# Pair features: the low-half subtraction on POOL in place of DVE, with the product scaled by ACT first

### What is the reference?

```python
diff = q[:, :, :, None, :] - k[:, :, None, :, :]
s = jnp.where(near0, R, jnp.sin(R * safe) / safe)      # safe: diff, or 1 where it is near 0
score = jnp.prod(s, axis=-1)
a4 = score ** 4
attn = a4 / (jnp.sum(a4, axis=-1, keepdims=True) + EPS)
out = jnp.einsum('bhqk,bhkd->bhqd', attn, v)
```

### What does the change do?

ACT scales the float32 product in place and then copies it to the float16 high half. POOL, in unit 2 of the three, subtracts the high half from the scaled product; DVE does so no more. Before the first step POOL subtracts a tile after it has multiplied the next one. The even powers on POOL move from units 2, 15, 19 and 24 of a step to units 1, 16, 19 and 25.

```diff
-EVENS = {2: (1, 1), 15: (2, 0), 19: (2, 1), 24: (3, 0)}
+EVENS = {1: (1, 1), 16: (2, 0), 19: (2, 1), 25: (3, 0)}
...
-                        nc.scalar.activation(part[:, slot, 0, :], uu[:, slot, :], ACT.Copy, scale=GSCALE).then_inc(high, 1)
+                        nc.scalar.activation(uu[:, slot, :], uu[:, slot, :], ACT.Copy, scale=GSCALE).then_inc(lifted, 1)
+                        act.wait_ge(lifted, TILES * g + tile + 1)
+                        nc.scalar.activation(part[:, slot, 0, :], uu[:, slot, :], ACT.Copy).then_inc(high, 1)
...
-                    def split_rest(g, tile):
-
-                        slot = tile % SLOTS
-                        dve.wait_ge(high, TILES * g + tile + 1)
-                        nc.vector.scalar_tensor_tensor(part[:, slot, 1, :], uu[:, slot, :], GSCALE, part[:, slot, 0, :],
-                                                       ALU.mult, ALU.subtract).then_inc(rest, 1)
-
...
-                                if c == 5 and w % EVERY == 1:
-                                    split_rest(j + 1, w // EVERY)
...
+                    def split_rest(g, tile):
+
+                        slot = tile % SLOTS
+                        pool.wait_ge(high, TILES * g + tile + 1)
+                        nc.gpsimd.tensor_tensor(part[:, slot, 1, :], uu[:, slot, :], part[:, slot, 0, :], ALU.subtract).then_inc(rest, 1)
+
...
                     for tile in range(TILES):
                         multiply(0, tile)
+                        if tile > 0:
+                            split_rest(0, tile - 1)
+                    split_rest(0, TILES - 1)
...
                             if w % EVERY == 0:
                                 multiply(j + 1, w // EVERY)
                             join(STEP * j + w + 1, w + 1)
+                            if w % EVERY == 2:
+                                split_rest(j + 1, w // EVERY)
                             if w in EVENS:
```

More of the change, by code:

```diff
@@ L582, in fast_attention @@
         out_stored = [sem("f_out_stored0"), sem("f_out_stored1")]
-        multiplied, high, rest, evened = sem("f_multiplied"), sem("f_high"), sem("f_rest"), sem("f_evened")
+        multiplied, lifted, high, rest, evened = sem("f_multiplied"), sem("f_lifted"), sem("f_high"), sem("f_rest"), sem("f_evened")
         chain_filled, exponent_filled, first_filled, last_filled = (sem("f_chain_filled"), sem("f_exponent_filled"),
@@ L966, in _ @@
                             exponent_job(0, 0, side, i)
-                    for tile in range(TILES):
-                        split_rest(0, tile)
                     exponent_job(1, 1, 0, 0)
```

### What does the profiler show before the change?

How to read it: one execution, slowest core, us unless ns; L and a number is a source line. 1 busy time by engine, 2 the same in 40 slices (tenths; PEclk the granted TensorE clock), 3 DMA queues, 4 the chain that set the end, 5 groups by cost and what they waited for, 6 DMA issues and landing times. The chain is left out here.

```text
span 7520.7 us, 98927 instructions
## 1 busy us (share of the span) xinstructions
PE 5556.8 (74%) x25873; PEld 2344.8 (31%) x25873; DVE 5993.3 (80%) x6424; ACT 4372.4 (58%) x5647; POOL 4668.3 (62%) x2209
## 2 busy tenths in 40 slices
PE   1102028888888888888888888888888888886877
PEld 1101013333333333333333333333333333332555
DVE  4234139999999999989999999999899999996444
ACT  3224126667666676666666666676666666664111
POOL 1122137777777787777777777777777777774000
PEclk6555569999999999999999999999999999997666
DMA  6776755555555555555555555555555555554010
GB/s 147 176 190 164 207 160 152 157 160 165 164 158 158 157 161 160 158 156 163 160 162 164 166 163 164 158 166 161 160 160 160 159 158 162 163 160 132 20 29 22
DMA packets 303806, 1140.45 MB, mean 152 GB/s; under 512 B 36941, under 2 KB 67892, under 8 KB 288756
## 3 DMA queue, kind: packets, MB, share of 16 engines
q1 hardware_dynamic: 303220, 1133.75, 51.4%
HBM read 797.41 MB, written 343.39 MB: 152 GB/s over the span
## 5 line engine op out<-in xcount | busy, mean ns | idle before, releaser
L757 PE MATMUL f_slots<-f_wq,f_wk 108*128 108x384 f16 x13828 | 3108.9, 337 | 575.7 <-DVE f_prod L983 244.3
L983 DVE SCALAR_TENSOR_TENSOR f_prod<-f_slots,f_prod 128x768 f32<-128x768 f32 x2592 | 2458.9, 949 | 263.9 <-PE f_slots L757 230.4
L983 DVE SCALAR_TENSOR_TENSOR f_expo<-f_slots,f_expo 128x768 f32<-128x768 f32 x2592 | 2455.5, 947 | 138.7 <-PE f_slots L757 67.8
L1017 POOL TENSOR_TENSOR f_expo<-f_expo,f_last 128x768 f32<-128x768 f32 x865 | 1596.3, 1845 | 1237.4 <-ACT f_last L876 1237.4
L757 PEld LDWEIGHTS f_slots<-f_wq,f_wk 108*128 108x128 f16 x13828 | 1075.3, 99 | 2778.6 <-DVE f_expo L983 978.5
L1023 POOL TENSOR_TENSOR f_prod<-f_prod,f_expo 128x768 f32<-128x768 f32 x864 | 1826.1, 2114 | 28.3 <-issue 22.4
L876 ACT ACTIVATE f_last<-f_slots 128x768 f32<-128x768 f32 x865 | 699.4, 809 | 811.9 <-PE f_slots L757 811.8
L748 PE MATMUL f_slots<-f_ex 98*128 98x384 f16 x5190 | 1044.9, 339 | 113.1 <-ACT f_last L876 56.4
L869 ACT ACTIVATE f_prod<-f_slots 128x768 f32<-128x768 f32 x865 | 701.8, 811 | 693.5 <-PE f_slots L757 691.2
L883 ACT ACTIVATE f_pow<-f_prod,f_r 128x768 f32<-128x768 f32 x864 | 803.4, 930 | 137.9 <-POOL f_prod L1023 137.9
L774 PE MATMUL f_av_ps<-f_pow,f_vv 128*17 128x384 f32 x3456 | 745.9, 511 | 138.9 <-ACT f_pow L887 137.6
(11 more groups left out here) (131 smaller groups left out, 3125.5 us busy)
## 6 DMA issues: line engine op xcount, KB each, us to landing
f_wq<-s_feat SPq DMA_DIRECT2D x195, 648.0 KB
f_wk<-s_feat SPq DMA_DIRECT2D x195, 648.0 KB
s_feat<-f_part SPq DMA_DIRECT2D x396, 288.0 KB, 5.2
f_uu<-s_qtrig SPq DMA_DIRECT2D x301, 216.0 KB
f_vb<-s_qtrig SPq DMA_DIRECT2D x301, 216.0 KB
f_uu<-s_ktrig SPq DMA_DIRECT2D x297, 216.0 KB
f_vb<-s_ktrig SPq DMA_DIRECT2D x297, 216.0 KB
f_odd<-s_qpows SPq DMA_DIRECT2D x66, 576.0 KB
```

What stands on the lines that cost most here:

```text
L757: mm = nc.tensor.matmul(slots[:, slot, k, 0:QC], wk[:, par, pair, kt], wq[:, par, pair, q], start=True, stop=True)
L983: nc.vector.scalar_tensor_tensor(limb, slots[:, CHAIN_SLOTS[c % 2], :, 0:QC], GNORM, limb, ALU.mult, ALU.mult).then_inc(chained, 1)
L1017: nc.gpsimd.tensor_tensor(expo[:, w % RING], expo[:, w % RING], last[:], ALU.mult).then_inc(joined, 1)
```

### How long did it take before?

| | before |
|---|---|
| median of three runs | 7513.35 us |
| the profiled execution's own time | 7522.49 us |
| its span | 7520.7 us |
| PE busy | 5556.8 us (74%) |
| DVE busy | 5993.3 us (80%) |
| ACT busy | 4372.4 us (58%) |
| POOL busy | 4668.3 us (62%) |
| POOL join, 128x768 | x865, mean 1845 ns |
| POOL complete, 128x768 | x864, mean 2114 ns |
| ACT high half, 128x1152 | x297, mean 1155 ns |
| POOL even powers, 128x1152 | x131, mean 2911 ns |

### Did it help?

New time over old: 1.0508, so slower.

The changed kernel takes 7898.18 us (median of four runs, 7868.87 to 7915.54): 1.0508 times the kernel before, 95% interval 1.0473 to 1.0543. It is slower by 5.1%, outside the range given.

The account below looks back on a forecast made before the run. DVE was taken to set the pace at 20.1 us a group, then POOL's order at 19.8: about 80 us gained, less 50 us for the values' load and 15 us at the start, giving 7500 us, range 7290 to 7630.

Parts of the forecast that it names:

- DVE's relief: Attention, DVE: the change takes the 2.14 us subtraction off DVE in each group, 617 us over 288 groups.
- The ring over POOL: Attention: POOL's subtraction, complete, multiply and next join, 9.0 us in a row, hold DVE's next second multiply; 19.8 us a group.
- 4.8 plus the 0.3 added for even powers: Third unit of a group: copy and join end 4.8 us after the second multiply; even powers add 0.3 us on average.
- 19.8 against 20.1, so about 80 us gained: Attention: a group of three units takes 19.8 us in place of 20.1, about 80 us gained over 288 groups.
- 17.0 + 2.14: Attention before the change, DVE per group: three units of 5.66 us make 17.0, and the subtraction adds 2.14 us.
- ACT's second pass "fits into its idle time": Attention, ACT: the added second pass fits into ACT's idle time; no cost was set down.
- The late load: Low half ready some 6 us later, so SP issues the values' load later; 50 us more of PE waiting.
- The start: Before the first step: POOL has nine subtractions more, partly behind transfers, 15 us.
- The strongest way to the other side: The 6 us of lateness reach PE in nearly every step, 160 us; with the weak gain about 7610 us.

### Why was the prediction wrong?

The main cause of the 385 us: the order of POOL's queue makes DVE, and PE behind it, wait once in nearly every group of three units (280 of 288), and PE's clock falls right after that wait. With the same operations on each engine and only POOL's queue reordered (subtraction one unit earlier, even powers in other units), the changed kernel went from 7898 to 7680 us, and with ACT's second pass left out of both, from 7910 to 7495 us, where the kernel before took 7514 to 7550 us beside them. With the subtraction alone moved one unit earlier the wait for the join was gone, and the time stayed at 7921 us: seven of nine groups became shorter, but two, in which PE waited 139 us for even powers that now stood behind the subtraction, grew by as much. So it is the order of POOL's queue as a whole that costs.

- **DVE's relief: roughly right in size, and it did not count.** It was said that 617 us of work would leave DVE. In the attention DVE's busy time fell from 5368 to 4859 us, 509 us. Its idle time grew by 876 us in return: between 1100 and 6950 us it stood 387 us more at POOL's join and 423 us more at PE's fills.
- **The ring over POOL: right in mechanism, and near in its total.** The prediction said that POOL's subtraction, complete, multiply and join in a row, 9.0 us, would hold DVE's next second multiply, and put a group at 19.8 us. The groups in which the clock never fell took 19.9 us on average; those are only 34, but with 16 unread matmuls put where PE stood idle, which held the clock up, 174 of them took 19.7. In part two errors cancelled. In these kernels DVE's second multiply started 8.65 us after the subtraction, not 9.0. From the second multiply of the third unit to the next subtraction it was 5.4 to 5.5 us, not 4.8 plus the 0.3 added for even powers, a figure that no row gives.
- **The step that failed: "19.8 against 20.1, so about 80 us gained".** The 20.1 us was the attention's length over its groups, and that average held groups with a fallen clock. Without them a group took 19.2 us before (175 of 287 groups), near the 17.0 + 2.14 of DVE's own work; the rest of the 20.1 had been put down to waits and exponent jobs. So 19.8 was already a loss of some 0.6 us a group, about 170 us (19.7 measured with the clock held up would be 140 us). A sum built from a stretch at full clock was compared with a mean over both clock levels.
- **The clock was left out, and it turned against the change.** The prediction had no term for it. Before, PE was at the lower of its two levels for 462 us of the attention; after, for 1376 us, the granted clock going from 0.96 to 0.89. It fell behind the new wait: in 280 of the 288 groups PE stood idle for about 1.6 to 2.4 us for the second multiply of the group's second unit (unit 1 of the three), and 252 of the 259 falls began between that multiply and the next unit's. With 16 unread matmuls put into that gap the granted clock came back to 0.95 and the kernel took 7814 us in place of 7898, though the wait for the join stayed at 460 us. The ordinary units won 254 us, and 155 us of it were lost at the boundaries between heads. So of the 385 us, 84 came back with the clock alone. The Trainium skill, "TensorE: Matmul & The Clock Gate", Part 1, says that the gate follows how busy PE has been recently; by that the trace agrees, in these gaps.
- **ACT's second pass "fits into its idle time": no net cost here, but not for that reason.** The changed kernel without it takes 7910 us, no less than with it. But the ordinary units were then 96 us shorter in all, and the units at the boundaries between heads 97 us longer: what the pass cost was hidden by the next limit, and not by ACT's idle time. On the kernel before it alone costs 1.4% (7647.6 us, interval 1.0103 to 1.0182), since it delays the copy that PE's next fills wait for; with POOL's queue in better order it costs 2.4 points (ratio 1.0188 with it, 0.9949 without). Moved behind that copy it costs still more (7852 and 8132 us): there it delays the squares.
- **The late load: right in direction.** 50 us were set down for it. PE's idle time ahead of unit 8's first fills, where the next head's features and values must be there, grew from 38 to 73 us; the waits that the values' load itself ended went from 41 to 33 us. With the clock held up by the unread matmuls that idle time became 162 us. It is a limit that lies close behind the others.
- **The start: near.** Nine subtractions more before the first step were put at 15 us; the first weighing came 11 us later.
- **The strongest way to the other side** was put at 7610 us, by the values' load coming late in nearly every step. The kernel went the other way by 385 us through waits in every group and the clock, neither of which that sentence had.

One gain of the move was seen only afterwards: POOL's complete fell from 2114 to 1824 ns. Before, one that began during DVE's subtraction took 2.94 us where others take 1.81:

```profile
3513.26 2.28 DVE L961 SCALAR_TENSOR_TENSOR f_part<-f_uu,f_part 128x1152 f16<-128x1152 f32 x1
...
3514.27 2.94 POOL L1023 TENSOR_TENSOR f_prod<-f_prod,f_expo 128x768 f32<-128x768 f32 x1
```

The Trainium skill, "SBUF — State Buffer", SBUF: two separate sides, says that a DVE operation with two SBUF inputs and a GpSimd operation that reads SBUF exclude each other, and that the one that starts first keeps the port. The rows agree: here the two overlap by 1.27 us and the complete is 1.13 us longer. Of 256 completes that overlapped with a subtraction, the 241 that started second were 1.05 us longer at a mean overlap of 1.29 us, and the 15 that started first were not longer. DVE paid as well: in the attention each of its 288 subtractions began while POOL was at work, overlapped with it by 0.87 us on average, and took 2.17 us; the nine ahead of the first step, which met no operation of POOL, took 1.36 us.

What stays open is where the rest of DVE's relief goes once the order is mended and the pass left out. Groups at full clock are then 18.4 us against 19.2, about 230 us over 288 groups, and the attention is only 43 us shorter. By units of a step, the 23 ordinary ones won 94 us against the kernel before, and the four at the boundaries between heads lost 53 us. 96 us of waiting for the values' load and 152 us more of half clock were seen with it, but neither was taken away by itself. A kernel with POOL's subtraction left where it was and only the even powers moved to the better places was not run either.

### What carries over to other kernels?

When a sum for a changed loop is built from a stretch at full clock, compare it with stretches of the kernel before that are also at full clock, and then ask what each new wait does to PE's clock: here a wait of 2 us made a group at full clock about 0.5 us longer (19.2 to 19.7), and holding the clock up gave back 0.9 us a group in the ordinary units. An engine in a ring with in-order queues has no idle time by its busy share (POOL at 62%, ACT at 58%): before work is put on it, write down who waits for the operation behind it, and where each operation stands relative to its neighbours in the queue. Work taken off the busiest engine pays only up to the next limit in line, here PE's fills and a head's loads.

### What did the runs show of the hardware?

- PE's clock fell right after idle stretches of some 1.6 to 2.4 us inside a loop in which PE was busy 85% of the time (5246 of 6150 us), and with 16 unread matmuls of 128 columns (1.06 us in all) in those stretches the granted clock of the attention was 0.95 in place of 0.89.
- POOL's subtraction of a float16 from a float32 tile of 128x1152 with a float16 result took 2385 ns, less than its float32 multiply of the same shape (2648 ns).
- POOL's even powers fell from 2911 to 2630 ns and its completes from 2114 to 1824 ns when DVE's subtraction, which reads two SBUF tiles, was gone. Of the completes that overlapped with it, only those that started second had been longer, by 1.05 us at a mean overlap of 1.29 us; the subtraction itself took 1.36 us when it met no operation of POOL and 2.17 us when it did.
